# The context's reversal and turns are put between the first normalised quarters, CT is copied last, and PSUM banks are rearranged

## The edit

On ScalarE the reversal of the context's first half is put between the second and the third normalised quarter. CRT is copied out of PSUM before CT. On TensorE only two quarters of CN are turned in the prologue, one pair of the warm-keeping matmuls is left out, and the reversed quarters alternate with the normalised ones; the other two quarters of CN are turned behind head 0, in the banks of the first two. The skip sums follow the turns at once, in banks 6, 7, 2 and 3, and the wait for the four skip products comes ahead of head 1. On VectorE `hskip` and the first half of XN times CR are put earlier. The copies of CN and CR get semaphores of their own.

```diff
+RBANK, KBANK = (6, 7, 0, 1), (6, 7, 2, 3)
...
-            normed(0, lambda b: forward(b)[:, :, ::-1])
+            for q in range(2):
+                normed_quarter(0, lambda b: forward(b)[:, :, ::-1], q)
             act.wait_ge(s_in["ctx0"], 16)
             act.activation(CR[:, 0:4, :, :], CN[:, 0:4, :].rearrange("c b (t m) -> c b t m", t=LT)[:, :, :, ::-1],
                            ACT.Copy).then_inc(s_rev[0], 1)
+            for q in range(2, 4):
+                normed_quarter(0, lambda b: forward(b)[:, :, ::-1], q)
...
+            def ctx_out(landed, dst, q, bnk, done):
+                act.wait_ge(landed, q + 1)
+                act.activation(turned_out(dst, q), turned_in(bnk), ACT.Copy).then_inc(done, 1)
+
             for q in range(4):
-                out_of_psum(0, CT, q, q + 1, 4 + q, s_ct)
+                ctx_out(s_rps, CRT, q, RBANK[q], s_crt)
             for q in range(4):
-                out_of_psum(0, CRT, q, 8, q, s_crt)
+                ctx_out(s_cps, CT, q, 4 + q % 2, s_ct)
             act.wait_ge(s_in["cst"], 16)
...
             norm_stats(0, lambda q: dve.wait_ge(s_in["x" + str(q // 2)], 16))
+            dve.wait_ge(s_in["cst"], 16)
+            dve.wait_ge(s_in["small"], 32)
+            dve.tensor_scalar(hskip[:, :], K[:, K_HEAD:K_HEAD + P], skipc[:, 0:1], None, ALU.mult).then_inc(s_vc, 1)
             v_out_of_psum((0, 1))
+            CRf = CR.rearrange("c b t m -> c b (t m)")
+
+            def v_times_ctx(half):
+                b = slice(4 * half, 4 * half + 4)
+                dve.wait_ge(s_xn[0], 4 * half + 4)
+                dve.wait_ge(s_rev[half], 1)
+                dve.tensor_tensor(XS[:, b, :], XN[:, b, :], CRf[:, b, :], ALU.mult).then_inc(s_vc, 1)
+
+            v_times_ctx(0)
...
+            v_out_of_psum((2,))
+            v_times_ctx(1)
+            v_out_of_psum((3,))
...
+            def turn_ctx(q):
+                pe.wait_ge(s_in["ctx" + str(q // 2)], 16)
+                if q >= 2:
+                    pe.wait_ge(s_ct, q - 1)
+                turn_four(half_of(CN), q, 4 + q % 2).then_inc(s_cps, 1)
+
+            def turn_reversed(q):
+                pe.wait_ge(s_rev[q // 2], 1)
+                if q >= 2:
+                    pe.wait_ge(s_tv[0], q - 1)
+                turn_four(lambda b, t: CR[:, b, t, :], q, RBANK[q]).then_inc(s_rps, 1)
+
+            def skip_sums(q):
+                pe.wait_ge(s_vc, 2 + q // 2)
+                if q < 2:
+                    pe.wait_ge(s_crt, q + 1)
+                else:
+                    pe.wait_ge(s_tv[0], q + 1)
+                pe.matmul(bank(KBANK[q]), hskip[:, :], XS[:, 2 * q:2 * q + 2, :].rearrange("c b l -> c (b l)"),
+                          start=True, stop=True).then_inc(s_skip, 1)
+
+            turn_normed(0, 0)
+            keep_warm(7, WARM_V)
+            turn_ctx(0)
+            turn_normed(0, 1)
+            turn_ctx(1)
+            keep_warm(7, WARM_V)
+            turn_reversed(0)
+            turn_reversed(1)
+            turn_normed(0, 2)
+            turn_reversed(2)
+            turn_normed(0, 3)
+            turn_reversed(3)
             for q in range(4):
-                turn_normed(0, q)
-                if q < 3:
-                    keep_warm(7, WARM_V)
-                pe.wait_ge(s_in["ctx" + str(q // 2)], 16)
-                turn_quarter(0, half_of(CN), q, 4 + q)
-            for q in range(4):
-                pe.wait_ge(s_rev[q // 2], 1)
-
-                pe.wait_ge(s_tv[0], q + 1)
-                turn_quarter(0, lambda b, t: CR[:, b, t, :], q, q)
+                skip_sums(q)
...
             pe.wait_ge(s_crt, 4)
-            convolve(0, 0)
+            convolve_head(0, 0, 0)
+            for q in range(2, 4):
+                turn_ctx(q)
+            pe.wait_ge(s_skc, 4)
+            convolve(0, 1)
             back(0)
```

More of the change, by code:

```diff
@@ L223, in gated_layers @@
         s_tv = [sem(f"turned{n}") for n in range(4)]
+        s_cps = sem("ctx_in_psum")
+        s_rps = sem("reversed_ctx_in_psum")
         s_ct = sem("ctx_turned")
@@ L773, in v_out_of_psum @@
                 for q in quarters:
-                    dve.wait_ge(s_tp[0], 2 * q + 1)
+                    dve.wait_ge(s_tp[0], q + 1)
                     dve.tensor_copy(turned_out(VT, q), turned_in(q)).then_inc(s_tv[0], 1)
             norm_stats(0, lambda q: dve.wait_ge(s_in["x" + str(q // 2)], 16))
+            dve.wait_ge(s_in["cst"], 16)
+            dve.wait_ge(s_in["small"], 32)
+            dve.tensor_scalar(hskip[:, :], K[:, K_HEAD:K_HEAD + P], skipc[:, 0:1], None, ALU.mult).then_inc(s_vc, 1)
             v_out_of_psum((0, 1))
+            CRf = CR.rearrange("c b t m -> c b (t m)")
[5 more added lines that the diff above has]
+            v_times_ctx(0)
             dve.wait_ge(s_in["ctx1"], 16)
@@ L802, in _ @@
                 dve.wait_ge(s_skip, q + 1)
-                dve.tensor_tensor(XS[:, b, :], bank(4 + q).rearrange("c (b l) -> c b l", b=2), CRf[:, b, :],
+                dve.tensor_tensor(XS[:, b, :], bank(KBANK[q]).rearrange("c (b l) -> c b l", b=2), CRf[:, b, :],
                                   ALU.mult).then_inc(s_skc, 1)
@@ L1079, in _, with turn_four, turn_quarter @@
         def _(pe):
-            def turn_quarter(n, src, q, bnk):
+            def turn_four(src, q, bnk):
                 for k in range(4):
                     last = pe.transpose(PS[:, bnk, P * k:P * k + P], src(2 * q + k // LT, k % LT), ident)
-                last.then_inc(s_tp[n], 1)
+                return last
+            def turn_quarter(n, src, q, bnk):
+                turn_four(src, q, bnk).then_inc(s_tp[n], 1)
             def keep_warm(bnk, count):
@@ L1142, in turn_and_route @@
                     turn_logits(q)
[L1145 to L1149, removed]
             def convolve_head(a, i, u):
```

## What the kernel has to compute

```python
x = x + tanh(g_xattn[0]) * L0_xattn(layernorm(x), k, bias, ctx, ctx, 8)

def L0_xattn(v, k, bias, x1, x2, num_heads):        # D = 128 channels, H = 16 heads of 8
    kv = vr[:, :, :, None, :] * x2r[:, :, None, :, :]        # 8 x 8 pairs of each head
    y = irfft(rfft(kv, n=2 * L) * k_f, n=2 * L)[..., :L]     # causal convolution along L
    y = y + kv * skip
    return einsum('bhijl,bhil->bhjl', y, x1r).reshape(B, D, L)
```

## Where the time went without the edit

| | |
|---|---|
| time, median of three (lowest to highest) | 507.25 us (504.5 to 508.92) |
| the profiled execution, its own time | 505.07 us |
| its span in the profile | 503.3 us |
| TensorE matmul busy | 481.9 us, 96% |
| VectorE busy | 306.8 us, 61% |
| GpSimd busy | 184.6 us, 37% |
| ScalarE busy | 171.4 us, 34% |
| chain that ended last, share of TensorE | 84% |

### Profiler output for the unedited kernel

The page is one execution under the profiler, slowest core; times in us unless marked ns, Lnnn a source line. Parts: engine busy times, 40 slices in busy tenths (PEclk is TensorE's granted clock), DMA queues, the critical chain, the costliest instruction groups (busy, mean ns, idle before and its releaser), DMA issues.

```text
span 503.3 us, 6837 instructions
## 1 busy us (share of the span) xinstructions
PE 481.9 (96%) x1937; PEld 334.4 (66%) x1942; DVE 306.8 (61%) x468; ACT 171.4 (34%) x332; POOL 184.6 (37%) x203
## 2 busy tenths in 40 slices
PE   6999999989998799988999999999999999999995
PEld 3644454545565344457788888888888888888884
DVE  3669983322223499877776656666656656565655
ACT  2500007323330500166444343443434443434431
POOL 4497422731116887370122232313232222223120
PEclk8899999999999899999999999999999999999999
DMA  7299200222233112300533524344343525343412
GB/s 232 85 350 377 66 1 2 83 63 85 83 94 99 47 43 54 123 1 21 147 111 111 145 84 135 101 118 119 100 128 91 146 73 146 80 139 94 125 42 85
DMA packets 29405, 53.20 MB, mean 106 GB/s; under 512 B 4174, under 2 KB 17518, under 8 KB 29391
## 3 DMA queue, kind: packets, MB, share of 16 engines
q1 hardware_dynamic: 19776, 38.94, 27.3%
q10 hardware_dynamic: 8126, 10.03, 5.9%
q0 software_dynamic: 1488, 4.07, 2.3%
HBM read 46.70 MB, written 6.32 MB: 105 GB/s over the span
## 4 chain that ended last, share of the span: by engine, by line
PE 84%; DVE 4%; POOL 4%; DMA 3%; issue 2%; ACT 2%; DVEq 0%; POOLq 0%; ACTq 0%
PE PS L1364 17%; PE PS L1365 17%; PE PS L1366 17%; PE PS L1277 5%; PE PS L1161 5%; PE PS L1163 5%; PE PS L1162 5%; PE PS L1295 2%; PE PS L1090 2%; PE PS L1083 2%; POOL xsort L469 1%; POOL XS L492 1%; DMA X<-x 1%; ACT XN L533 1%; PE PS L1119 1%
## 5 line engine op out<-in xcount | busy, mean ns | idle before, releaser
L506 POOL TENSOR_TENSOR WL<-WR,WH 128x512 fp32r<-128x512 f32 x64 | 70.3, 1101 | 196.1 <-ACT WH L669 196.1
L1364 PE MATMUL PS<-XH,WH 128*128 128x512 f32 x256 | 99.8, 390 | 0.0
L1365 PE MATMUL PS<-XL,WH 128*128 128x512 f32 x256 | 99.6, 389 | 0.0
L1366 PE MATMUL PS<-XH,WL 128*128 128x512 f32 x256 | 99.6, 389 | 0.0
L704 ACT ACTIVATE HI<-TK 128x512 fp32r<-128x512 f32 x64 | 40.4, 632 | 111.3 <-DVE TK L1026 109.2
L1026 DVE TENSOR_TENSOR TK<-SI,WB 128x512 f32<-128x512 f32 x64 | 70.8, 1107 | 6.4
L1031 DVE TENSOR_TENSOR LO<-TK,HI 128x512 fp32r<-128x512 f32 x64 | 44.3, 693 | 46.2 <-ACT HI L704 45.8
L1020 DVE TENSOR_TENSOR SI<-SI,PS 128x512 f32<-128x512 f32 x64 | 44.0, 687 | 45.2 <-ACT SI L697 43.3
L1364 PEld LDWEIGHTS PS<-XH,WH 128*128 128x128 f32 x256 | 48.1, 188 | 10.2 <-POOL WL L506 0.3
L1366 PEld LDWEIGHTS PS<-XH,WL 128*128 128x128 f32 x256 | 48.1, 188 | 10.1
L1365 PEld LDWEIGHTS PS<-XL,WH 128*128 128x128 f32 x256 | 48.1, 188 | 9.8
(11 more groups left out here) (158 smaller groups left out, 599.3 us busy)
## 6 DMA issues: line engine op xcount, KB each, us to landing
WB<-wtok SPq DMA_DIRECT2D x64, 256.0 KB, 4.3
WR<-w SPq DMA_DIRECT2D x32, 384.0 KB, 3.1
GU<-gu ACTq DMA_DIRECT2D x8, 512.0 KB, 6.5
TW<-kp SPq DMA_DIRECT2D x16, 128.0 KB, 5.6
DN<-dn ACTq DMA_DIRECT2D x8, 256.0 KB, 7.0
TW<-kp1d SPq DMA_DIRECT2D x16, 128.0 KB, 2.9
xsort<-zero ACTq DMA_DIRECT2D x1, 1920.0 KB, 9.7
XB<-xsort SPq DMA_DIRECT2D x15, 128.0 KB, 2.1
```

Of the source, the lines that this page charges most:

```text
L506: pool.tensor_tensor(WL[:, u, w], WR[:, u, w], WH[:, u, w].bitcast(F32), ALU.subtract).then_inc(s_wl[part], 1)
L1364: pe.matmul(dst, high, xh, start=start, stop=False)
L1365: pe.matmul(dst, high, xl, start=False, stop=False)
L1366: return pe.matmul(dst, low, xh, start=False, stop=stop)
```

## Measured

New time over old: 1.0085, so slower.

| | before | changed |
|---|---|---|
| time, median of 22 runs each (lowest to highest) | 506.2 us (504.24 to 509.3) | 510.01 us (507.14 to 513.08) |
| ratio to the kernel before, 95% interval | | 1.0085 [1.0065, 1.0105] |
| span of the profiled execution | 503.3 us | 508.4 us |

By the ratio the changed kernel is 0.85% slower, with an interval that stands for 3.3 to 5.3 us; the medians differ by 3.8 us, which is 0.75%.

What follows compares the result with a forecast made beforehand. TensorE's own sequence was taken to set the time where the change acts. Head 1 starting 2.5 us later plus 2 us for a low clock made 4.5 us, or 511.8 us, range 508.6 to 514.4.

Steps and rivals of the forecast that it cites:

- nothing behind the convolution takes the delay back: Behind the first convolution: no slack to take back the loss, since TensorE is busy for 96% of the span.
- The other side: Tanh and skip products done while head 0 runs: head start of 2.5 us less 0.9 for turns, 505.7 us.
- the likeliest class, within 1%: Whole kernel: chance 0.54 of a time within 1%, against 0.43 slower and 0.03 faster by over 1%.
- The term for the low clock: TensorE after about 4.2 us idle: granted clock 0.50 for 6 us, about 3 us lost, counted at two thirds, 2 us.
- The delay of head 1: First convolution: head 1 waits for four skip products behind the Tanh, until 29.4 us instead of 26.9, losing 2.5 us.
- The start of head 0: First convolution: CRT and VT complete at 19.8 us, one product of 1.93 us, head 0 at about 21.8 instead of 24.33.

## Review

### Why the prediction was right, and which of its sizes were off

**The cause.** The four skip products wait for the gates' Tanh. In ScalarE's program the Tanh stands behind the last copy of CT, which the change made wait for a turn behind head 0, and it ran only then. TensorE in turn waits for the skip products ahead of head 1. The Tanh came at 25.16 us, VectorE had been idle for 6.90 us, TensorE for 3.54 us, and head 1 began at 27.93 us. Moving the Tanh alone ahead of CT's copies, with the rest of the change kept, took the time from 511.8 to 505.6 us and the end of the first convolution from 68.55 to 62.81 us. Putting the two turns ahead of head 0 instead, which cuts the same chain at another link, gave 507.3 us, beside 507.0 us of the kernel before. The order of the other turns, the banks and the missing pair of warm-keeping matmuls were in both, so they cannot be what made the kernel slower. Nor can the late CT: with the early Tanh its last copy still began at 24.28 us, against 24.48.

The Trainium skill, "PSUM — Partial Sum Buffer", in its section "Engine vs sequencer instructions", says that the queues of ScalarE, VectorE and GpSimd are strictly first in, first out. The trace agrees: the Tanh needed nothing of CT, and ran at 25.16 us behind CT's last copy, or at 17.83 us when it stood ahead of them.

**The sum.** Two further traces of the kernel before have the first convolution end at 64.61 and 64.32 us, 64.5 on average; the changed kernel ends it at 68.38 us, 3.9 us later, and the medians of 22 runs each differ by 3.8 us. The spans of the profiled executions say the same, 508.4 us against 504.4 and 504.3. (Run again on one chip the medians differed by 4.8 us, 511.77 against 507.01, so that the last tenths of this agreement are luck.) The 3.9 us divide so:

- The late start of head 1. It would have begun near 25.9 us (64.5 less 38.6, the time of 15 heads of 2.57 us), and began at 27.93: 2.0 us.
- The clock. From 27.93 to 31.00 us it was 0.50, so 3.07 us gave the work of 1.5 us at the full level, and from 31 to 36 us it was 0.99: about 1.6 us lost. A second trace of the changed kernel lost 1.7 us. With 14 matmuls on ones in the gap the clock stayed at 1.00, and head 1 began late all the same, but took 2.86 us instead of 4.40.
- The rest, 0.3 us, comes with the start after a wait: the first two matmuls of head 1 took 1.12 us instead of 0.86 also where the clock held.

The same split can be estimated from the runs without the traces. The span times its mean granted clock is roughly the time that the kernel would take with the clock at 1.00 throughout. It averages 501.0 us in the 22 runs of the changed kernel and 499.1 us in 29 runs of the kernel before, with standard errors of 0.1 us: 1.9 us more, which no clock explains. The rest of the difference is clock, with means of 0.985 and 0.988.

**What was right.** That the change starts head 0 earlier and still delays head 1, by the Tanh, was the mechanism, and each link of it stands in the trace. That nothing behind the convolution takes the delay back was right: 3.9 us there, and 4.0 us between the spans of the same traces. The other side was priced at 505.7 us if the Tanh and the skip products were done while head 0 runs; the kernel with the early Tanh, which makes just that true, took 505.6 us. In part that is luck, as it was priced as 1.6 us off a starting time of 507.25 us and came 1.45 us under 507.01. The time, 510.01 us, lies within the range of 508.6 to 514.4, and the likeliest class, within 1%, was the one that came.

**What was mis-sized.** The time lies 1.8 us below the forecast of 511.8. Some 1.05 us of that is the starting time, 507.25 us as the median of three runs, where 22 runs of the kernel before have 506.2. The other 0.7 us is the change itself, forecast at 4.5 us (2.5 for the late head 1 and 2 for the clock) and measured at 3.8.

- The term for the low clock. The prediction took 6 us of it, or 3 us lost, from the only trace that it had, and counted two thirds, 2 us. What was lost was 1.6 us in one trace and 1.7 us in the other. The 6 us were an outlier: in seven other traces the same stretch of the prologue had a mean of 0.72, not 0.50.
- The delay of head 1, forecast at 2.5 us and measured at 2.0. Head 1 was put at 29.4 us and came at 27.93, 1.5 us sooner. About 1.0 us of that the kernel before shares when its prologue has the higher clock, as its head 1 came near 25.9 us and not at 26.9. The other 0.5 us are the four skip products: counted at 0.74 us each, 3.0 us, they took 2.48 us back to back. That is most of why TensorE idled 3.54 us and not 4.2.
- The start of head 0. It was put at 21.8 us, behind the first product, which was to begin at 19.8. The product began at 18.52, and what head 0 followed was the skip sums, which ended at 20.94 us. So that step named the wrong predecessor. It did no harm, since the kernel before starts head 0 at 23.41 and 23.12 us in its two further traces: a head start of 2.3 us, against 2.5 forecast.

The Trainium skill, "TensorE: Matmul & The Clock Gate", in its section "What's actually happening", says of the slow start that the number of matmuls in it differs from run to run of one kernel. The traces show the like for a low stretch in the prologue, behind an idle one: of three traces of the kernel before, the stretch from 9.9 to 15.9 us had a granted clock of 0.50 once and 0.72 twice.

**What stays open.** How much the rest of the change is worth by itself. With the early Tanh the first convolution ended 1.5 to 1.8 us sooner than in the two further traces of the kernel before, and the medians differ by 1.45 us (505.56 against 507.01), but the interval of the ratio, 0.9955 to 1.0008, still includes no difference. Span times mean clock tells more: 497.7 us in 12 runs against 499.1, with standard errors of 0.1, at the same mean clock of 0.988. So a gain of about 1.4 us is likely.

Also open is why one reload of the matrix tile TW took 7.88 us in the kernel with the filled gap, which hid part of the clock's gain; it was seen in one trace only. And that kernel took 3.3 us less than the changed one beside it, though its first convolution ended only 0.6 to 0.7 us sooner. Its trace lacks a low stretch between 226 and 240 us that both traces of the changed kernel have; whether that has to do with the gap is not shown.

### What to carry to other kernels

When work is moved later on one engine, look for what stands behind it in that engine's queue and who waits for that: here a 0.20 us Tanh for four scalars, which needed none of the moved copies, held up two engines and cost 3.9 us. Here the gap on TensorE was paid twice, once as a late start and once in the clock after it (2.0 and 1.6 us). Take the size of a clock dip from more than one trace of the kernel before, as the one trace here held 3.0 us of loss where two others had 1.7. And where runs differ by their clock, compare span times mean clock too: that told apart two kernels whose ratio did not.

### What the runs showed of the hardware

- After 3.54 us without a matmul the granted clock was 0.50 (1.2 GHz) from 27.93 to 31.00 us in one trace; both traces of the changed kernel have a mean of 0.66 from 27 to 32 us. After 0.97 us without a matmul it stayed at 1.00, in one trace.
- Filling that gap with matmuls on ones kept the clock at 1.00, but brought the heads so close to the reload of TW that TensorE idled 0.56 us for one; that reload took 7.88 us to land, against a median of 5.6 in the same kernel. One trace shows it.
- Runs of one kernel spread by 5 to 6 us (507.14 to 513.08), and it goes with the mean granted clock: the changed kernel's fastest run had 0.993, its slowest ones 0.98. Its span times its clock spreads by 2.2 us.
